# A post-norm decoder layer: values of all heads made first, by tiles of tokens

## What was changed

All values are computed before any query or key, by seven tiles of 128 tokens and two halves of 512 features, with tokens as the stationary side, so they come out by tokens. ScalarE copies them from PSUM, and 28 transfers inside the chip move them to rows by sequence. The first half of the features is computed for all seven tiles at once, in seven PSUM banks, slice by slice of the contraction as inputs arrive. A step then has the projections of queries and keys alone; the second mixing of a pair moves behind the first projection of the next step and has a PSUM bank of its own. The first half of the output weights is loaded and split during the steps. The attention of the last pair stands among the products of four output groups instead of among projections. The diff is cut to its core.

```diff
-        w_raw = [at(f"w_raw{i}", [P, KT, P], W0 + 12288 * i) for i in range(3)]
-        w_hi = [at(f"w_hi{i}", [P, KT, P], W0 + 12288 * i + 4096, F32R) for i in range(3)]
-        w_lo = [at(f"w_lo{i}", [P, KT, P], W0 + 12288 * i + 8192, F32R) for i in range(3)]
-        w_mix = at("w_mix", [P, KT, P], W0 + 36864)
+        w_raw = [at(f"w_raw{i}", [P, KT, P], Q0 + 12288 * i) for i in range(2)]
+        w_hi = [at(f"w_hi{i}", [P, KT, P], Q0 + 12288 * i + 4096, F32R) for i in range(2)]
+        w_lo = [at(f"w_lo{i}", [P, KT, P], Q0 + 12288 * i + 8192, F32R) for i in range(2)]
+        w_mix = at("w_mix", [P, KT, P], Q0 + 24576)
+        warm = at("warm", [P, HT], Q0 + 24576)
...
+        wv_hi, wv_lo, wv_raw = [[at(f"{name}{c}", [P, KT, HALF], where + off, dt)
+                                 for c, where in enumerate((S0, W0))]
+                                for name, off, dt in (("wv_hi", 0, F32R), ("wv_lo", 16384, F32R),
+                                                      ("wv_raw", 16384, F32))]
+        v_tile = [[at(f"v_tile{c}_{i}", [P, HALF], A0 + 2048 * (TILES * c + i))
+                   for i in range(TILES)] for c in range(2)]
+        v_rows = at("v_rows", [S, KT, B - 1, P], A0 + 28672)
+        v_last = at("v_last", [S, KT, P], S0 + 28672)
...
+        def heads_bank(p, r):
+            return bank[7] if r and p < last_p else HEADS
+        def value_bank(c, i):
+            return bank[i] if c == 0 else bank[(i + 7) % 8]
...
+            def load_wv(c, k):
+                sp.dma_start(wv_raw[c][:, k, :].rearrange("p (s f) -> p s f", s=4),
+                             qkv_w[4 * c:4 * c + 4, 2, :, k, :].rearrange("s p f -> p s f")
+                             ).then_inc(wv_in[c][k], 16)
+            def load_w(s, w):
+                if s:
+                    sp.wait_ge(w_mixed, 2 * (s - 1) + w + 1)
+                sp.dma_start(w_raw[w][:, :, :], qkv_w[s, w]).then_inc(w_in[w], 16)
+            def move_v(c, i):
+                sp.wait_ge(v_kept, TILES * c + i + 1)
+                for b, s, r, n in segments(i):
+                    to = (v_rows[s:s + n, 4 * c:4 * c + 4, b, :] if b < B - 1 else
+                          v_last[s:s + n, 4 * c:4 * c + 4, :])
+                    sp.dma_start(to, v_tile[c][i][r:r + n, :].rearrange("p (s f) -> p s f", s=4)
+                                 ).then_inc(v_in[c], 16)
+            for k in range(1, KT):
+                load_x_feat(k)
+                load_wv(0, k)
+            for k in range(KT):
+                load_wv(1, k)
...
+            sp.wait_ge(v_done, 1)
+            load_w(0, 0)
+            load_w(0, 1)
+            for i in range(TILES):
+                move_v(0, i)
+            load_w(1, 0)
+            load_w(1, 1)
+            for i in range(TILES):
+                move_v(1, i)
 
...
+            load_w(2, 0)
+            load_w(2, 1)
             for q in range(NB):
                 load_wo(0, q)
-            sp.wait_ge(proj_done, 6 * PAIRS)
+            for s in range(3, PAIRS):
+                load_w(s, 0)
+                load_w(s, 1)
+            sp.wait_ge(proj_done, 4 * PAIRS)
+            load_x(0)
             for q in range(NB):
                 load_wo(1, q)
+            for i in range(1, 4):
+                load_x(i)
             for m in range(4):
                 load_cf(m)
...
-            def turn_v(s, h):
-                pe.wait_ge(v_kept, 2 * s + h + 1)
-                for b in range(HB):
-                    last = pe.transpose(TURN[h][0:S, b * P:(b + 1) * P],
-                                        v_feat[:, HB * h + b, :], ident[:, :])
-                last.then_inc(v_turned, 1)
+            def value_part(c, k, i, a, w):
+                return pe.matmul(value_bank(c, i)[:, :], a[:, k, tile_of(i)], w[c][:, k, :],
+                                 start=(k == 0 and a is x_hi and w is wv_hi),
+                                 stop=(k == KT - 1 and a is x_lo))
+            def value(c, i):
+                for k in range(KT):
+                    for a, w in ((x_hi, wv_hi), (x_hi, wv_lo), (x_lo, wv_hi)):
+                        last = value_part(c, k, i, a, w)
+                last.then_inc(v_done, 1)
 
...
             def mix_heads(p, r):
                 pe.wait_ge(prob_t_kept, 4 * p + 2 * r + 2)
-                pe.wait_ge(v_tok_kept, 2 * p + r + 1)
-                if any_yet(2 * p + r):
-                    pe.wait_ge(heads_rest, 2 * p + r)
-                for b in range(HB):
+                pe.wait_ge(v_in[p // 4], 16 * MOVES)
+                before = 2 * p - 1 if r == 0 and p <= last_p else 2 * p if p < last_p else 2 * p + r
+                if any_yet(before):
+                    pe.wait_ge(heads_rest, before)
+                for b in range(HB * r, HB * r + HB):
                     for h in range(2):
-                        last = pe.matmul(HEADS[HD * h:HD * h + HD, b * S:(b + 1) * S],
-                                         v_tok[:, HB * r + b, HD * h:HD * h + HD],
-                                         prob_t[2 * r + h][:, b, :], start=True, stop=True)
+                        v = v_rows[:, p, b, :] if b < B - 1 else v_last[:, p, :]
+                        last = pe.matmul(heads_bank(p, r)[HD * h:HD * h + HD,
+                                                          (b - HB * r) * S:(b - HB * r + 1) * S],
+                                         v[:, HD * h:HD * h + HD],
+                                         prob_t[2 * r + h][:, b - HB * r, :], start=True, stop=True)
                 last.then_inc(heads_done, 1)
 
             def step(s, u):
                 p, up = s - 1, 1 - u
-                pe.wait_ge(w_rest, 3 * (s - 1) + 1)
-                pe.wait_ge(v_kept, 2 * (s - 1) + 1)
+                pe.wait_ge(w_rest, 2 * s + 1)
+                pe.wait_ge(qk_kept, 4 * p + 3)
                 project(0, 0, PROD[0])
-                if any_yet(4 * (p - 1) + 4):
-                    pe.wait_ge(prob_t_kept, 4 * (p - 1) + 4)
-                turn_v(p, 1)
+                if p:
+                    mix_heads(p - 1, 1)
                 pe.wait_ge(qk_kept, 4 * p + 4)
-                if any_yet(4 * p):
+                if p:
                     pe.wait_ge(masked, 4 * p)
                 score(p, up, 0)
-                pe.wait_ge(v_kept, 2 * (s - 1) + 2)
                 project(0, 1, PROD[1])
                 pe.wait_ge(masked, 4 * p + 2)
                 score(p, up, 1)
-                pe.wait_ge(w_rest, 3 * (s - 1) + 2)
+                pe.wait_ge(w_rest, 2 * s + 2)
                 pe.wait_ge(qk_kept, 4 * s + 1)
                 project(1, 0, PROD[0])
                 turn_prob(p, 0)
...
                 project(1, 1, PROD[1])
                 mix_heads(p, 0)
                 turn_prob(p, 1)
-                pe.wait_ge(w_rest, 3 * (s - 1) + 3)
-                pe.wait_ge(qk_kept, 4 * s + 3)
-                project(2, 0, PROD[0])
-                mix_heads(p, 1)
-                pe.wait_ge(qk_kept, 4 * s + 4)
-                project(2, 1, PROD[1])
-                pe.wait_ge(prob_t_kept, 4 * p + 3)
-                turn_v(s, 0)
 
...
             for k in range(KT):
-                for w in range(3 if k < EARLY else 2):
-                    pe.wait_ge(w0_rest[w], 1 + (k >= 2) + (k >= 4))
-                    if k == 0:
-                        pe.wait_ge(x_rounded, 1)
-                    else:
-                        pe.wait_ge(x_rest, k + 1)
-                    for h in range(2):
-                        last = first_part(k, w, h)
-                        if k == KT - 1:
-                            last.then_inc(proj_done, 1)
-            pe.wait_ge(w0_rest[2], len(HEAD))
-            for h in range(2):
-                for k in range(EARLY, KT):
-                    last = first_part(k, 2, h)
-                last.then_inc(proj_done, 1)
+                pe.wait_ge(x_rounded, k + 1)
+                pe.wait_ge(wv_rounded, k + 1)
+                for i in range(TILES):
+                    value_part(0, k, i, x_hi, wv_hi)
+                pe.wait_ge(wv_rest, k + 1)
+                for i in range(TILES):
+                    value_part(0, k, i, x_hi, wv_lo)
+                pe.wait_ge(x_rest, k + 1)
+                for i in range(TILES):
+                    last = value_part(0, k, i, x_lo, wv_hi)
+                    if k == KT - 1:
+                        last.then_inc(v_done, 1)
+            pe.wait_ge(wv_rest, 2 * KT)
+            for i in range(TILES):
+                if i:
+                    pe.wait_ge(v_kept, i)
+                value(1, i)
+            pe.wait_ge(w_rest, 1)
+            pe.wait_ge(v_kept, TILES + 2)
+            project(0, 0, PROD[0])
+            pe.wait_ge(v_kept, TILES + 3)
+            project(0, 1, PROD[1])
+            pe.wait_ge(w_rest, 2)
+            pe.wait_ge(qk_kept, 1)
+            project(1, 0, PROD[0])
+            pe.wait_ge(qk_kept, 2)
+            project(1, 1, PROD[1])
+            pe.wait_ge(v_kept, 2 * TILES)
```

(324 more changed lines are left out.)

104 lines of the change are left out of this document (10 added, 94 removed).

## The computation

```python
q = (hidden_states @ Wq).reshape(b, s, HEADS, HEAD_DIM)
k = (hidden_states @ Wk).reshape(b, s, HEADS, HEAD_DIM)
v = (hidden_states @ Wv).reshape(b, s, HEADS, HEAD_DIM)
...
logits = jnp.where(causal, logits, MASK_VAL)
logits = logits / jnp.sqrt(jnp.float32(HEAD_DIM))
attn = jax.nn.softmax(logits, axis=-1)
out = jnp.einsum('bhqk,bhkd->bhqd', attn, v)
out = out.transpose(0, 2, 1, 3).reshape(b, s, e)
return out @ Wo
...
x = _layernorm(x + _L0_attn_ref(x, L0_attn_Wq, L0_attn_Wk, L0_attn_Wv, L0_attn_Wo), axis=-1)
```

## Baseline

| what | value |
|---|---|
| time, median of 3 (lowest, highest) | 564.5 us (564.27, 565.64) |
| the profiled execution's own time | 564.91 us |
| its span in the profile | 562.7 us |
| TensorE matmul busy | 554.3 us (99%), 3110 matmuls |
| TensorE weight load busy (overlaps the matmuls) | 466.6 us (83%) |
| VectorE, ScalarE, GpSimd busy | 201.2, 221.9, 208.6 us |
| TensorE's share of the chain that ended last | 91% |

### Its profile

How to read it: one execution, slowest core, us unless ns; L and a number is a source line. 1 busy time by engine, 2 the same in 40 slices (tenths; PEclk the granted TensorE clock), 3 DMA queues, 4 the chain that set the end, 5 groups by cost and what they waited for, 6 DMA issues and landing times.

```text
span 562.7 us, 8030 instructions
## 1 busy us (share of the span) xinstructions
PE 554.3 (99%) x3110; PEld 466.6 (83%) x3110; DVE 201.2 (36%) x479; ACT 221.9 (39%) x537; POOL 208.6 (37%) x172
## 2 busy tenths in 40 slices
PE   8999999999999999999999999999999999999995
PEld 5998898988988898988888888768777687877784
DVE  5715224052241421513621543326344514332321
ACT  4335335244253342524645344144563452522221
POOL 0156134252331443311045655153884772600100
PEclk9999999999999999999999999999999999999999
DMA  8612121021110211400009946669757654460001
GB/s 317 219 37 77 38 76 37 1 76 38 63 50 1 75 38 40 149 0 1 1 29 303 217 122 186 166 208 285 198 175 229 173 155 122 168 185 38 0 38 75
DMA packets 23540, 62.00 MB, mean 110 GB/s; under 512 B 3352, under 2 KB 5272, under 8 KB 23504
## 3 DMA queue, kind: packets, MB, share of 16 engines
q1 hardware_dynamic: 23216, 61.23, 35.8%
q10 hardware_dynamic: 288, 0.26, 0.1%
HBM read 54.14 MB, written 3.67 MB: 103 GB/s over the span
## 4 chain that ended last, share of the span: by engine, by line
PE 91%; POOL 5%; DMA 2%; ACT 1%; DVE 1%; issue 0%; SPq 0%; POOLq 0%; ACTq 0%; DVEq 0%
PE bank L429 37%; PE bank L602 23%; PE bank L695 6%; PE bank L529 5%; PE bank L670 5%; PE bank L450 3%; PE bank L480 3%; PE bank L469 2%; POOL cf_lo L1507 2%; POOL ffn L1530 2%; DMA cf_raw<-ctx_feat 1%; PE bank L442 1%; PE bank L647 1%; DMA x_raw<-x_feat 1%; PE bank L715 1%; PE bank L658 1%
## 5 line engine op out<-in xcount | busy, mean ns | idle before, releaser
L429 PE MATMUL bank<-x_hi,w_hi 128*128 128x448 f32 x336 | 126.8, 377 | 0.0
L429 PE MATMUL bank<-x_lo,w_hi 128*128 128x448 f32 x336 | 122.8, 366 | 0.0
L429 PE MATMUL bank<-x_hi,w_lo 128*128 128x448 f32 x336 | 122.5, 364 | 0.0
L602 PE MATMUL bank<-ffn,act_hi 128*128 128x512 f32 x224 | 71.0, 398 | 0.0
L602 PE MATMUL bank<-wo,act_hi 128*128 128x512 f32 x224 | 69.7, 393 | 0.0
L1507 POOL TENSOR_TENSOR cf_lo<-cf_raw,cf_hi 128x752 fp32r<-128x752 f32 x32 | 56.9, 1804 | 33.7 <-ACT cf_hi L951 33.7
L429 PEld LDWEIGHTS bank<-x_hi,w_hi 128*128 128x128 f32 x336 | 63.1, 188 | 7.0
L429 PEld LDWEIGHTS bank<-x_hi,w_lo 128*128 128x128 f32 x336 | 63.2, 188 | 5.0
L429 PEld LDWEIGHTS bank<-x_lo,w_hi 128*128 128x128 f32 x336 | 63.2, 188 | 4.2
L1477 POOL TENSOR_TENSOR w_lo<-w_mix,w_hi 128x1024 fp32r<-128x1024 f32 x14 | 35.9, 2568 | 81.2 <-ACT w_hi L817 81.2
L836 ACT ACTIVATE prob<-prob,shift 112x112 f32<-112x112 f32 x128 | 47.9, 376 | 42.5 <-DVE shift L1234 42.5
(11 more groups left out here) (117 smaller groups left out, 903.0 us busy)
## 6 DMA issues: line engine op xcount, KB each, us to landing
cf_raw<-ctx_feat SPq DMA_DIRECT2D x32, 376.0 KB, 5.2
w_raw<-qkv_w SPq DMA_DIRECT2D x21, 512.0 KB, 3.3
ctx_tok<-ctx_tok SPq DMA_DIRECT2D x24, 448.0 KB
half_raw<-ffn_w SPq DMA_DIRECT2D x16, 256.0 KB, 4.5
x_raw<-x_feat SPq DMA_DIRECT2D x8, 448.0 KB, 6.6
out<-y_t SPq DMA_DIRECT2D x6, 512.0 KB, 3.0
wo_raw<-wo_w SPq DMA_DIRECT2D x8, 256.0 KB, 5.7
half_raw<-wo_w SPq DMA_DIRECT2D x8, 256.0 KB, 5.2
```

Source lines behind the costliest of these rows:

```text
L429: last = pe.matmul(to[:, 0:HT], a[:, k, :], b[:, k, HT * h:HT * h + HT], start=(k == 0 and b is x_hi and a is w_hi[w]), stop=(k == KT - 1 ...
L602: last = pe.matmul(to[:, :], a[:, k, cols], weight(of, n, k, w), start=(k == 0 and a is act_hi and w == 0), stop=(ends and k == KT - 1 and ...
```

## Timing with the edit

The edit saved 1.6% of the run time.

| what | before | after |
|---|---|---|
| time, median | 564.5 us | 555.15 us (555.06 to 555.77) |
| ratio of after to before, 95% interval | | 0.9837 [0.9823, 0.9851] |
| span of the profiled execution | 562.7 us | 553.2 us |
| TensorE matmul busy | 554.3 us, 3110 matmuls | 545.4 us, 2998 matmuls |
| TensorE's share of the chain that ended last | 91% | 99% |

The account below looks back on a forecast made before the run. TensorE, busy 99% of the span, was taken to set the end. Its queue loses 86.3 us and gains 77.0 us, net 9.3 us less; 564.5 - 9.3 + 0.7 for the last attention = 555.9 us, range 553 to 560.

Parts of the forecast that it names:

- 64 turns of values: TensorE's queue: two turns of 0.44 us leave each step, 0.9 us in the first; most of the gain.
- The value products: On TensorE: same arithmetic as 336 products of 512 columns, 0.229 us each, 77.0 us added for the removed value projections.
- the wider product gains almost nothing for each column: Value products of 512 columns on TensorE: per column almost no gain over the old ones.
- The other engines fit the shorter step: Steps: ScalarE, VectorE and GpSimd need 17, 13 and 14 us in 40 us, lose value work, and still fit.
- A step was predicted at 25.3: Each step on TensorE: shrinks from 36.1 to about 25.3 us.
- The last attention was allowed 0.7 us of waiting: Last attention: products of two microseconds to hide behind instead of projections of five, so 0.7 us was added.

## Review

### Why the prediction was right

**The main cause was named and sized.** From 8.18 us in the old kernel and from 7.05 us in the new one to the cross-attention, TensorE has no pause over 0.12 us in the old and none in the new, so what leaves its queue leaves the time. The prediction said that the 64 turns of values that TensorE no longer makes are most of the gain, and they are. In the chain before, four of them took 0.44 us, 7.0 us in all, out of 9.4 us gained. With 64 turns of that kind added to the changed kernel it took 563.02 us, against 555.15 us without them and 564.4 us for the kernel before. With 42 of the 64 turns left out of the old kernel, that kernel alone fell by 4.4 us, to 560.03 us. The two runs go in opposite directions from opposite kernels and give the same price, 0.10 to 0.12 us for a turn.

**The value products were expected to gain 2.2 us, and gained 3.** They cost 79.2 us before and 76.24 us after; the prediction had 79.2 and 77.0. Its remark that the wider product gains almost nothing for each column sits beside these 2.2 us, which it did not explain. (The 4.87 us that it took for the second value projection of a step belong to a projection of queries; the value projection took 4.88 us, so the sum is not touched.) Part of the gain is the wider product: 76.24/336 = 0.227 us for 512 columns against 0.203 us for 448, 0.443 against 0.453 ns for each column, or 1.7 us over all columns. The other part is that in the old kernel a stretch of projections behind a score or a mixing takes 5.06 us and one behind a turn 4.87 us. One of the two value projections of a step stood behind a mixing, and the one long stretch of values has no such neighbours: seven times 0.19 us. Neither part was isolated by a run; both are read from the two chains.

"TensorE: Matmul & The Clock Gate" in the Trainium skill, section "Back-to-back issue gap", gives N/2.4 + 2.5 ns for an isolated product of N columns, which is 189 and 216 ns for 448 and 512 columns, and says that a stream of weight loads and products runs closer together, at about 131 ns for 512 columns. The traces show 203 and 227 ns, above both. An estimate by the formula in the Trainium skill is 336 x 215.8 ns = 72.5 us for the value products, 3.7 us below the measured 76.24 us; the measurement decides.

**The other engines fit the shorter step, as predicted.** A step went from 36.1 to 25.6 us, and TensorE waited for none of them. The last of the 28 transfers that bring the values to rows by sequence was issued at 84.6 us, and each landed within 4.7 us; the first reader runs at 125.4 us.

**A step was predicted at 25.3 and took 25.6 us.** This is the term that was mis-sized against the change: the projections kept their count, but three of the four in a step became 0.09 to 0.10 us longer, 2.0 us over seven steps. The prediction took their time over from the old kernel.

**The earlier start was left out of the prediction.** It assumed that the opening begins as before. The old opening waited for the rest of the first slice of the inputs before its third product; the new one has seven products of rounded parts to run meanwhile, and begins its gapless stretch at 7.05 in place of 8.18 us. With the old wait put back into the new kernel, the first product moved to 8.29 us and the end moved with it, to 556.43 us in one run, against 555.15 us. The size differs between executions: the stretch began at 7.67 us in the run of the old kernel with fewer turns, and at 7.29 and 7.82 us in two runs of the new one with the opening as it is.

**The last attention was allowed 0.7 us of waiting and had none.** The 144 output products around it took 33.6 us, cut into six pieces, against 33.0 us in three pieces in the old kernel, so the term had its size in another shape, which is luck. What the place hides was shown by taking it away: with the last attention ahead of the output products, TensorE waited 10.1 us more, and the kernel took 570.59 us in one run. The old kernel hid the first half of the same attention beside its last projections and the second half beside 54 of the output products, not beside projections alone; so the new place preserves the gain rather than making it.

The misses were -1.1 us (start), -0.8 us (values) and +2.0 us (steps). That they cancel to 0.1 us is luck. The total is 0.8 us below the forecast of 555.9 us; the last step of the old kernel, which was 0.6 us longer than the prediction's sum had it, and the 0.4 us gained behind the first turn of a tile are of this size. The mechanism and its main term were right; the close total is partly chance.

### What to carry to other kernels

Where one engine has no pause, price a change by what leaves and enters that engine's queue, with times from one stretch to the next in the chain and not mean durations: a turn here is 0.11 us, while its mean duration is 0.27 us. A product can give its result in the layout that the next one reads if the other operand is made stationary; that removes a turn for no extra arithmetic, where the buffers allow it; here 28 transfers inside the chip came in its place, and no engine of the chain waited for them. Ask of each stage that is moved whether something long enough still stands beside its latency, because the engine can pay twice: with the last attention ahead of the output products TensorE lost 10.1 us in waits and 2.6 us at the lower clock behind them.

### What was not expected of the hardware

Projections of the same shape run at one of two paces, 0.203 or 0.207 us for each matmul, for a whole stretch of 24 with the same kind of work ahead of it (4.87 or 4.97 us behind a turn, 5.06 or 5.15 us behind a score), with the granted clock at 1.00 in both. Which stretch has which pace is the same in every step. The load of the other engines does not order them: a projection beside 0.42 us of VectorE, 4.34 us of GpSimd and no DMA had the slow pace, and one beside 3.32 us of VectorE, 4.42 us of GpSimd and no DMA the fast one. With eight added turns ahead of its scores a projection went from the slow pace to the fast (5.15 to 5.06 us), with the other engines about as busy as before (VectorE 2.41 and 2.59 us), so what TensorE ran before it seems to matter. What decides the pace stays open; it was worth 2.0 us here.

With the last attention ahead of the output products, the granted clock showed a mean of 0.55 in a stretch in which TensorE worked 1.79 us of 6, behind one of 2.63 us of 6, and 0.50 in the next 5 us. The groups that ran there took 1.7 to 1.8 in place of 0.8 to 0.9 us. It was back at 1.00 in the stretch that began 3.3 us after the output products did.
